# A recurrence and alignment kernel: new order of its projections, prefix scans and products, and of its flag products

## What was changed

In the recurrence the order of projections becomes lambda, z, v, x, and the four banks are taken over in that order. The first three v projections of a group are issued one body earlier. The lambda projection of group g+2 comes around chunk 3 of the chain, z and the first v projections inside the four levels, in halves. The four prefix scans of group g+2 move from the time of chunk 0 into the levels, one per level. The products U, KB and X are each made in two halves, one before and one after the start of a chunk of the chain. The query of chunk 0 of the next group (`chain_q`, `chain_start`) is issued ahead of the end of the body before it. The Gram matrix is issued after the chain.

In the alignment the flags of the first four groups are made behind skew 9 and behind the last skew, on TensorE and ScalarE. The gathering of the meeting rows reads R and M directly with masked selectors (32 rows by 32) and no longer ScalarE copies (`hold`), so 32 ScalarE operations and two VectorE operations are gone, and the sum lands in one bank.

```diff
-                before = {"l": ("z", 0), "v": ("l", 0), "x": ("v", 0), "z": ("x", 1)}[kind]
-                if not (kind == "z" and isinstance(G, int) and G == 0):
-                    te.wait_ge(ev[before[0]], CT * (G - before[1]) + c + 1)
-                if kind == "z" and c == 0:
+                start = isinstance(G, int) and G == 0
+                before = {"l": ("x", 1), "z": ("l", 0), "v": ("z", 0), "x": ("v", 0)}
+                if start:
+                    before.update(l=("z", 0), v=("l", 0))
+                if not (start and kind == "z"):
+                    te.wait_ge(ev[before[kind][0]], CT * (G - before[kind][1]) + c + 1)
+                if kind == ("z" if start else "l") and c == 0:
                     te.wait_ge(ld[f"x{par}"], (G - par + 2) * (8 * KD))
...
+                if n == 0:
+                    te.wait_ge(s_t, TOPS * (g + 1))
...
             te.wait_ge(s_const, 9)
             for c in range(CT):
                 project("l", 0, 0, c)
+            for c in range(CT - 1):
+                project("v", 0, 0, c)
 
             def body(g, par, chain, do_vx, do_zl):
                 nxt = 1 - par
                 if chain:
-                    chain_q(g, par, 0)
-                if do_vx:
-                    project("v", g + 1, nxt, 0)
-                if chain:
                     chain_p(g, par, 0)
                 if do_vx:
-                    for c in range(1, CT):
-                        project("v", g + 1, nxt, c)
+                    project("v", g + 1, nxt, 3)
+                    project("x", g + 1, nxt, 0, (0,))
                 if chain:
                     chain_q(g, par, 1)
                 if do_vx:
-                    project("x", g + 1, nxt, 0)
+                    project("x", g + 1, nxt, 0, (1,))
                 if chain:
                     chain_p(g, par, 1)
                 if do_vx:
-                    for c in range(1, CT):
-                        project("x", g + 1, nxt, c)
+                    project("x", g + 1, nxt, 1)
+                    project("x", g + 1, nxt, 2, (0,))
                 if chain:
                     chain_q(g, par, 2)
-                if do_zl:
-                    project("z", g + 2, par, 0)
+                if do_vx:
+                    project("x", g + 1, nxt, 2, (1,))
                 if chain:
                     chain_p(g, par, 2)
+                if do_vx:
+                    project("x", g + 1, nxt, 3)
                 if do_zl:
-                    project("z", g + 2, par, 1)
-                    project("z", g + 2, par, 2)
-                if do_vx:
-                    gram(g + 1, nxt)
+                    project("l", g + 2, par, 0, (0,))
                 if chain:
                     chain_q(g, par, 3)
                 if do_zl:
-                    project("z", g + 2, par, 3)
+                    project("l", g + 2, par, 0, (1,))
                 if chain:
                     chain_p(g, par, 3)
+                if do_zl:
+                    for c in range(1, CT):
+                        project("l", g + 2, par, c)
+                if do_vx:
+                    gram(g + 1, nxt)
+                    chain_q(g + 1, nxt, 0)
+                if do_zl:
+                    project("z", g + 2, par, 0)
 
                 for lv in range(len(LEVELS)):
-                    if do_zl:
-                        project("l", g + 2, par, lv, (0,))
+                    kind, c = [("z", 1), ("z", 2), ("z", 3), ("v", 0)][lv]
                     if do_vx:
                         level_y(g + 1, lv)
                     if do_zl:
-                        project("l", g + 2, par, lv, (1,))
+                        project(kind, g + 2, par, c, (0,))
                     if do_vx:
                         level_t(g + 1, lv)
+                    if do_zl:
+                        project(kind, g + 2, par, c, (1,))
+                if do_zl:
+                    for c in range(1, CT - 1):
+                        project("v", g + 2, par, c)
...
                 if do_zl:
+                    if chain:
+                        act.wait_ge(s_h, NCH * (g + 1) + 1)
                     for c in range(CT):
-                        evac_z(g + 2, c)
+                        evac_l(g + 2, par, c)
+                    evac_z(g + 2, 0)
                 for lv in range(len(LEVELS)):
                     if do_vx:
                         evac_y(G, lv)
-                    if do_zl:
-                        if chain and lv == 0:
-                            act.wait_ge(s_h, NCH * (g + 1) + 1)
-                        evac_l(g + 2, par, lv)
+                    if do_zl and lv + 1 < CT:
+                        evac_z(g + 2, lv + 1)
+                if do_zl:
+                    evac_v(g + 2, par, 0)
...
+            def prefix(G, par, n):
+
+                if n == 0:
+                    dve.wait_ge(ev["l"], CT * (G + 1))
+                    if isinstance(G, int) and G == 0:
+
+                        dve.memset(lam[par][:, 0:CB, 1:2], 0.0).then_inc(s_fix, 1)
+                        dve.wait_ge(s_fix, 1)
+                    else:
+                        dve.wait_ge(s_ginv, CT * G)
+                dve.tensor_tensor_scan(flat(S, n), keep[:, :, :].rearrange("p s l -> p (s l)"), flat(lam[par], n),
+                                       0.0, ALU.mult, ALU.add).then_inc(s_scan, 1)
+
+            def half(i):
+                return slice(SEG // 2 * i, SEG // 2 * (i + 1))
+
+            def make_u(G, par, i):
                 dve.wait_ge(ev["v"], CT * (G + 1))
-                if isinstance(G, int) and G == 0:
+                if isinstance(G, int) and G == 0 and i == 0:
                     dve.memset(V[par][:, 0:CB, 0:1], 0.0).then_inc(s_fix, 1)
                     dve.wait_ge(s_fix, 2)
                 dve.wait_ge(s_gex, CT * (G + 1))
-                dve.tensor_tensor(U[par][:, :, :], U[par][:, :, :], V[par][:, :, :], ALU.mult).then_inc(s_u, 1)
-
-            def make_k(G, par):
+                dve.tensor_tensor(U[par][:, half(i), :], U[par][:, half(i), :], V[par][:, half(i), :], ALU.mult).then_inc(s_u, 1)
...
+            for n in range(NCH):
+                prefix(0, 0, n)
+
             def body(g, par, do_chain, do_vx, do_zl):
                 nxt = 1 - par
-
-                if do_chain:
-                    chain_start(g, par, 0)
-                if do_vx:
-                    prefix(g + 1, nxt)
+                makes = (make_u, make_k, make_b)
+
                 if do_chain:
                     chain_end(g, par, 0)
-                    chain_start(g, par, 1)
-                    if not do_vx:
-                        gate(g, 0)
-                if do_vx:
-                    make_u(g + 1, nxt)
-                if do_chain:
-                    chain_end(g, par, 1)
-                if do_vx:
-                    make_k(g + 1, nxt)
-                if do_chain:
-                    chain_start(g, par, 2)
-                    if not do_vx:
-                        gate(g, 1)
-                if do_vx:
-                    make_b(g + 1, nxt)
-                if do_chain:
-                    chain_end(g, par, 2)
+                for n in range(1, NCH):
+                    if do_vx:
+                        makes[n - 1](g + 1, nxt, 0)
+                    elif do_chain:
+                        gate(g, n - 1)
+                    if do_chain:
+                        chain_start(g, par, n)
+                    if do_vx:
+                        makes[n - 1](g + 1, nxt, 1)
+                    if do_chain:
+                        chain_end(g, par, n)
                 if do_vx:
                     make_kb(g + 1, nxt)
-                if do_vx:
                     make_a(g + 1, nxt)
+                    t_start(g + 1, nxt)
+
+                for n in range(NCH):
+                    if do_zl:
+                        prefix(g + 2, par, n)
+                    if do_chain and do_vx and n < NCH - 1:
+                        gate(g, n)
+                    if do_vx:
+                        if n == NCH - 1:
+                            chain_start(g + 1, nxt, 0)
+                        level(g + 1, nxt, n)
                 if do_chain:
-                    chain_start(g, par, 3)
-                    if not do_vx:
-                        gate(g, 2)
-                if do_vx:
-                    t_start(g + 1, nxt)
-                if do_chain:
-                    chain_end(g, par, 3)
-
-                for n in range(NCH):
-                    if do_vx:
-                        level(g + 1, nxt, n)
-                    if do_chain and (do_vx or n == NCH - 1):
-                        gate(g, n)
-                if do_chain:
+                    gate(g, NCH - 1)
                     dve.wait_ge(s_g, NCH * (g + 1))
...
+        FLAGS_AT = {9: (0, 1), len(SKEWS) - 1: (2, 3)}
...
             def gather(lane):
 
-                te.wait_ge(s_held, 2 * (lane + 1))
-                own, below = held[:, lane % 4, 0, :], held[:, lane % 4, 1, :]
```

(101 more changed lines are left out.)

17 lines of the change are left out of this document (2 added, 15 removed).

## The program it belongs to

```python
xi, z = split(x @ Win.T)
lam = exp(-8 * softplus(omega) * sigmoid(xi @ Wl.T + bl))
v = xi @ Wv.T + bv
def step(h_prev, inp):
    vh = sum(v_t * h_prev); vv = sum(v_t * v_t)
    Qh = h_prev - 2.0 * v_t * (vh / vv)
    h = lam_t * Qh + (1.0 - lam_t) * x_t
y = (silu(z) * h) @ Wout.T
x = layernorm(x + y)
# alignment of ctx (154 rows) to x (1024 tokens), for each sequence
D = pairwise_euclidean(ctx, x)
R = dtw_cost(D)          # r = d + min(up, left, diagonal)
i, j = backtrack(R)      # from the last cell to the first
x = layernorm(x + zeros.at[j].add(ctx[i]))
x = layernorm(x + real(ifft(fft(x) @ w)) + bias)
```

## The kernel as it stood

| | before |
|---|---|
| median of 3 runs | 770.62 us (768.35 to 775.32) |
| profiled execution, its own time | 765.75 us |
| its span | 764.0 us |
| PE busy | 593.0 us (78%) |
| DVE busy | 575.9 us (75%) |
| ACT busy | 349.1 us (46%) |
| granted TensorE clock, mean | 0.847 |
| start of chunk 0 of the chain on VectorE, three groups apart | 220.44 and 358.17 us: 45.9 us a group |
| stages by time | recurrence up to about 420 us, distances to 529 us, alignment to 700 us, output after it |

### Profiler output for the unedited kernel

How to read it: one execution, slowest core, us unless ns; L and a number is a source line. 1 busy time by engine, 2 the same in 40 slices (tenths; PEclk the granted TensorE clock), 3 DMA queues, 4 the chain that set the end, 5 groups by cost and what they waited for, 6 DMA issues and landing times. The chain is left out here.

```text
span 764.0 us, 23428 instructions
## 1 busy us (share of the span) xinstructions
PE 593.0 (78%) x9836; PEld 372.0 (49%) x9836; DVE 575.9 (75%) x1779; ACT 349.1 (46%) x773; POOL 12.2 (2%) x25
## 2 busy tenths in 40 slices
PE   5889889888889798889543599997677284566996
PEld 2334444344434344444242487786674172444885
DVE  4046787878978688797877779877873878886995
ACT  1474533736345363542600155554114244465897
POOL 0000000000000000000000400000001000000000
PEclk9999999999999999999955699998558555555999
DMA  8001000000101001000000630002000000000023
GB/s 258 0 1 30 2 28 3 28 3 3 29 2 29 3 18 47 1 2 3 0 3 1 223 73 3 2 2 67 11 6 0 0 0 4 3 4 2 29 85 110
DMA packets 22479, 21.31 MB, mean 28 GB/s; under 512 B 1066, under 2 KB 20837, under 8 KB 22373
## 3 DMA queue, kind: packets, MB, share of 16 engines
q1 hardware_dynamic: 22373, 19.77, 8.5%
HBM read 15.58 MB, written 4.19 MB: 26 GB/s over the span
## 5 line engine op out<-in xcount | busy, mean ns | idle before, releaser
L143 PE MATMUL bank<-xT,win_t 128*128 128x512 f32 x256 | 124.4, 628 | 12.3 <-DMA xT<-in_x_t 7.8
L143 PE MATMUL bank<-xT,wc 128*128 128x512 f32 x256 | 130.5, 629 | 2.7 <-ACT HG L290 2.7
L143 PEld LDWEIGHTS bank<-xT,win_t 128*128 128x128 f32 x256 | 47.7, 198 | 61.1 <-issue 53.8
L936 PE MATMUL b_bank<-wout,HG 128*128 128x256 f32 x256 | 65.4, 401 | 7.9 <-DMA wout<-in_wout_t 7.9
L143 PEld LDWEIGHTS bank<-xT,wc 128*128 128x128 f32 x256 | 43.9, 193 | 34.5 <-issue 32.1
L936 PEld LDWEIGHTS b_bank<-wout,HG 128*128 128x128 f32 x256 | 47.9, 196 | 17.0 <-DMA wout<-in_wout_t 8.2
L508 DVE TENSOR_TENSOR_SCAN H<-lam,E 128x528 f32<-128x528 f32 x32 | 40.2, 1257 | 1.1
L320 ACT ACTIVATE U<-S,slope 128x512 f32<-128x512 f32 x32 | 20.8, 721 | 44.0 <-DVE S L401 43.9
L290 ACT ACTIVATE HG<-bank 128x512 f32 (+1 forms) x32 | 18.8, 598 | 48.4 <-PE bank L143 47.9
L1265 PE MATMUL c_bank<-tri,Zd 32*32 32x32 f32 x1472 | 29.5, 255 | 13.1 <-issue 11.4
L1307 PE MATMUL c_bank<-unit,Zd 32*32 32x32 bf16 x616 | 20.8, 193 | 23.3 <-DVE Zd L1548 19.3
(11 more groups left out here) (241 smaller groups left out, 1279.2 us busy)
## 6 DMA issues: line engine op xcount, KB each, us to landing
xT<-in_x_t SPq DMA_DIRECT2D x16, 256.0 KB, 3.3
x_all<-in_x_tok SPq DMA_DIRECT2D x8, 512.0 KB, 8.5
out_y<-x_all SPq DMA_DIRECT2D x8, 512.0 KB, 2.9
HG<-in_wlv_t SPq DMA_DIRECT2D x1, 2048.0 KB, 11.3
win_t<-in_win_t SPq DMA_DIRECT2D x1, 1024.0 KB, 5.2
ctxT<-in_ctx_t SPq DMA_DIRECT2D x1, 616.0 KB, 5.5
HG<-in_win SPq DMA_DIRECT2D x1, 512.0 KB, 6.6
wout<-in_wout_t SPq DMA_DIRECT2D x1, 512.0 KB, 3.9
```

The costliest lines, as they stand in the source:

```text
L143: return te.matmul(PJ[c][:, :], lhs, xT[:, par, k, :, :], start=(k == 0), stop=(k == KD - 1))
L936: last = te.matmul(PO[i % 2][:, 0:D], token_tile(HG[:, c], i), wout[:, c, :], start=(c == 0), stop=(c == CT - 1))
```

## Timing with the edit

New time over old: 0.941, so faster.

The time went from 770.84 us (768.35 to 775.32) to 724.96 us (723.94 to 729.18), medians of four runs each: a ratio of 0.941, with an interval of 0.935 to 0.947. The profiled execution after has a span of 722.1 us, against 764.0 us.

| stretch | before | after | won |
|---|---|---|---|
| start to chunk 0's scan (`H`) of group 0 | 88.62 | 86.92 | 1.7 us |
| from there to the same scan of group 6 (six groups) | 275.86 | 256.04 | 19.8 us |
| from there to the same scan of group 7 | 44.65 | 42.17 | 2.5 us |
| from there to the first skew of the alignment | 120.19 | 119.82 | 0.4 us |
| first skew to the product that marks the crossings | 100.16 | 82.64 | 17.5 us |

What follows compares the result with a forecast made beforehand. No engine was taken as full in the recurrence: TensorE and VectorE wait for each other in turn, with TensorE's work as floor. Gains of 28 us there and 14 us in the alignment take 770.6 to 729 us, range 717 to 747 us.

Steps and rivals of the forecast that it cites:

- The period: Recurrence: filling idle times with scans, fetching v early and filling TensorE's list takes a group from 45.9 to about 42.5 us.
- the forecast's floor: Recurrence: no arithmetic goes away, so TensorE's work of 39 to 40 us a group bounds the period.
- How many groups profit: Recurrence: some seven full bodies each gain 3.4 us, 24 us together.
- the last two groups: End of the recurrence: 4.7 us of scans and part of v's wait go, less smaller products' cost; 4 us.
- both terms of the recurrence: Recurrence: 24 us from some seven full bodies and 4 us from the last two groups, in all 28 us.
- The smaller products: Last two groups of the recurrence: smaller products cost time, taken off within the 4 us gain, with no size of their own.
- Each idle time gets a scan: Recurrence: VectorE idles 1.40 us in each level; one scan of some 1.2 us goes into each idle time.
- TensorE's idle 1.20 us ahead of chunk 0's product: Recurrence, around chunk 0: TensorE idles 1.20 us because VectorE does four prefix scans of 4.69 us there.
- the forecast's strongest way to a slower kernel: Gather matmuls lag 10 us, full TensorE lists delay chunks 3 us a group; about 788 us, slower by over 1% 0.03.
- The wait of 14.1 us for the flags: Alignment: VectorE's wait for flags made behind the Fourier products goes away once the first are made earlier; 14 us.
- The 3.0 us at the end of the gather: Alignment: this wait stays as it is and is given no gain, less 0.5 us for two VectorE operations.
- The matmuls of the new gather: Alignment: small matmuls, issued one by one at the low clock, could fall behind the table by 10 us.

## Looking back

### Why the time came out near the forecast

**Main cause, by runs.** The recurrence gave 24.0 us of the 41.9 us between the traces, the alignment 17.5 us. In the recurrence VectorE's work stayed at 37 us a group, and its idle time fell from 8.8 to 5.6 us. Two moves did this together: the prefix scans went into the idle time of the inverse's levels, and v was projected one body earlier. With the scans alone put back at chunk 0 the kernel took 769.6 us, with the early v alone put back 756.8 us, against 725.0 us for the full change. Their periods, 48.4 and 47.3 us a group, are both above the 46.0 and 46.5 us that the recurrence of before took in two traces, so within the new order of projections neither move gives anything without the other. The rise of 44.7 and 31.8 us must therefore not be added. What either would give in the old order was not run, and the new order itself, the early query of chunk 0 and the later Gram matrix were not taken back alone.

**The period.** The forecast was 42.5 us a group, down from 45.9 us; measured were 42.7 us, down from 46.0 us. This step held, and the period stayed above the forecast's floor of 39 to 40 us, the work of TensorE, which is busy 39.1 us a group.

**How many groups profit.** The forecast counted seven full bodies at 3.4 us, 24 us. Only six show the full step (19.8 us). The stretch up to chunk 0's scan of group 0 gave 1.7 us, so the term measured 21.5 us. For the last two groups 4 us were forecast, mostly from scans of 4.7 us that leave them, and 2.5 us measured, from chunk 0's scan of group 6 to that of group 7. No prefix scan stands in that stretch in either kernel, and VectorE is busy 33.0 us in both: the last four scans, at 358.4 to 361.9 us before, lie in the sixth full group, so the forecast counted them twice. The 2.5 us are waits that fell, above all the 2.9 us for v. Between the traces both terms of the recurrence were too large, 28 against 24.0 us; by medians the recurrence part alone took off 26.2 us.

**The smaller products.** The forecast booked the halves as a cost. It did not see what their place is worth: with both halves behind the chunk's start the kernel took 736.9 us, 11.9 us more, since a chunk then took 5.72 instead of 5.17 us. The half ahead of the start covers TensorE's answer to the query. Undivided products were not run in the new order.

**Each idle time gets a scan.** The forecast had VectorE idle 1.40 us "in each level". Only three of the four levels had that wait before (18 waits in six groups), and these three got their scan: 0.36, 0.36 and 0.69 us are left. TensorE's idle 1.20 us ahead of chunk 0's product, which the forecast put down to the scans, ended with a small VectorE operation that came before them (220.53 us, the scans at 220.72 us). In the first level a wait is new that the forecast did not have, 1.41 to 1.80 us in every other group; it is there only where TensorE has just stopped for 1.21 to 1.59 us by itself, and 0.20 us elsewhere. Nor did the sum have a term for TensorE's list holding back the product of chunk 0: 10.4 us of waiting over six groups, 1.7 us a group. That is a part of the forecast's strongest way to a slower kernel. It happened, and was outweighed.

**The alignment.** The wait of 14.1 us for the flags went away as forecast. The 3.0 us at the end of the gather were left in the forecast "as it is", and that term was mis-sized: they went too, with the 0.5 us of two VectorE operations, so that the stretch lost 17.5 us (14.1 + 3.0 + 0.5 = 17.6 us). With the alignment part alone the stretch took 82.5 us, as in the full change, against 100.2 us before. With the recurrence part alone it took 98.6 us, as the wait for the flags was 12.6 us there, so the gain is 16.0 to 17.6 us; by medians the full change was 17.2 us faster than its recurrence part.

The matmuls of the new gather, feared as a way to a slower kernel, were the faster ones. Two rows each of TensorE's timeline, one lane of the gather, before and then after (the time from one row to the next counts, as the ends are modelled):

```profile
610.13 0.64 PE L1285 MATMUL c_bank<-held,flipf 128*128 128x64 f32 x2
610.56 0.63 PE L1284 MATMUL c_bank<-held,eye 128*128 128x64 f32 x2
```

```profile
578.48 0.46 PE L1302 MATMUL c_bank<-HG,meet 32*32 32x64 f32 x8
578.69 0.46 PE L1303 MATMUL c_bank<-HG,meet 32*32 32x64 f32 x8
```

Two passes over the full array took 0.43 us, eight passes over 32 by 32 parts of it took 0.21 us, both at half the clock (granted 0.50). A lane has two such rows, so it fell from 0.86 to 0.43 us, and below the 0.71 us that VectorE takes for a row of the table. So the matmuls kept up even at the low clock that the forecast feared. The Trainium skill says in "TensorEngine Tiling (Array Packing)", section "Overview", that the array can work as 16 independent tiles of 32 by 32. The trace fits that, with eight such passes in half the time of two full ones, but no run here shows how many of them ran side by side.

**The sum.** 28 and 14 us were forecast, and 24.0 and 17.5 us came between the traces: that two errors of some 4 us had opposite signs, and left the total at 41.9 us against 42 us, was luck. The median moved by 45.9 us, with an interval of the ratio from 0.935 to 0.947, which is 721 to 730 us. The 4 us between 41.9 and 45.9 us belong to the executions that were traced, as the one before was among the faster ones of its kernel.

**The clock, which stays open.** TensorE's granted clock was 0.93 to 1.00 in the six groups of before, and 1.00 in all six of after. Of the groups before, the two at 1.00 took 45.0 us, the four below it 45.9 to 46.8 us. So up to 1.0 us of the 3.3 us a group may be clock that came back once TensorE idled less. The rows do not separate it, though: two of the four slower groups also hold a stop of TensorE of over 3 us, and with the alignment part alone, whose recurrence is that of before, a group at 1.00 took 46.4 us. Seven added matmuls in one idle time of the kernel before took the half clock away there and left the period at 46.5 us, which the same recurrence also took without them. With the scans or the early v put back the clock was 0.93 to 0.97, so part of what these two kernels lost may be clock as well. How much of the gain is clock is not shown by any run.

### What to carry to other kernels

When several engines run lists in order, look for work on the critical engine that stands in its tightest stretch and is wanted late, and for a stretch in which the same engine waits in short turns with another; but follow what is wanted next once that work has gone, since here the move paid only together with the earlier v. A long product next to a short question to another engine is better cut in two, one piece ahead of taking the answer, than put wholly behind it. A forecast should look once at each engine's new list for what now stands ahead of a short urgent operation: here ten passes of projections. And before a new wait is put down to what stands ahead of it in a list, look whether it is there in every group: here the same table load stood there in all six, and the wait in three.

### What the runs showed of the hardware that was not expected

At both returns of the loop of two bodies TensorE of the kernel before stood still with nothing that the profile shows to wait for, and then ran at half the clock. Its timeline at the first, with four passes in 3.44 us where four take 1.98 us at the full clock:

```profile
171.16 0.45 PE L190 MATMUL bank<-Tm,Ym 32*32 32x32 f32 x32
174.86 0.58 PE L198 MATMUL bank<-H,U 128*32 128x1 f32 x32 [3.25 <-issue]
175.37 3.44 PE L143 MATMUL bank<-xT,wc 128*128 128x512 f32 x4
```

The other such idle time was 3.65 us, at 266.79 us. In the kernel after there is none at the loop's return (ten passes that start at 165.84 us run straight on into the chain's product at 170.24 us), but one of 1.2 to 1.6 us in the middle of every other body, inside the first query of the next group:

```profile
193.00 0.34 PE L201 MATMUL bank<-H,U 128*32 128x1 f32 x23
194.93 0.25 PE L201 MATMUL bank<-H,U 128*32 128x1 f32 x9 [1.59 <-issue]
```

The periods after alternate with it: 43.3, 41.9, 43.7, 41.9, 43.4 and 41.9 us, and VectorE's wait in the first level is 0.20 us longer than each of the three stops (1.41, 1.80 and 1.51 us against 1.21, 1.59 and 1.31 us). With the early v put back, so that no projections stand at the end of a body, there were both kinds: 3.58 and 3.33 us at the loop's returns, and 1.3 to 1.5 us inside a body.

The Trainium skill says in "Runtime: NRT & Kernel Launch", section "Instruction fetch mechanics", that a taken branch to a target outside what the sequencer holds has to wait until it is fetched. The idle times at the loop's return stand where such a branch is taken, but no run here shows that they are a fetch, nor why there is none with the new order. Those inside a body stand at no branch, and their cause stays open.
